# Two passes of eight sequences through four stages become one pass of sixteen

## The edit

The loop over parts is gone: a, l, b and m each run once, over sixteen sequences (128 steps in a, 16 full iterations in l and m, 8 groups in b). To make room, the tables of a are given back after it, `w.y` goes, and a local stack normalises its inputs itself, a pair of sequences at a time into two small buffers, and turns them pair by pair: pairs 0 and 1 into banks of their own in the first iteration, the later ones inside the iterations into the bank that the turned probabilities use (`PT`). One `Ln` and one `Exp` over all tiles give the inverse deviations where b used `Sqrt` and `reciprocal`, and a no longer makes them per tile for its output. In b, ScalarE copies the norms from PSUM to SBUF, and what waited for the bounds or products to be done with the bank waits for that copy. The first load brings all tokens, and the last stage only stores. `keep_clock` reads another table, and two of it are put ahead of the first turn in l and m.

```diff
-NB, QB = 2, 8
-PAIRS, PARTS = BATCH // NB, BATCH // QB
+NB, QB = 2, 16
+PAIRS = BATCH // NB
...
+        with ExitStack() as of_a:
+            def sb_a(name, shape):
+                return of_a.enter_context(nc.sbuf_tensor(name, shape, F32))
+
+            w.rope_a = sb_a("rope_a", [P, TPB, 2, DH])
+            w.wqkv_a = sb_a("wqkv_a", [P, QW + 2 * KW])
+            w.wo_a = sb_a("wo_a", [P, SLOTS, D])
+            w.bias_a = sb_a("bias_a", [P, TPB, HQ, T])
+            setup(nc, a, consts, w)
             attention_a(nc, w)
-            local_stack(nc, w, "l", finish=False)
-            attention_b(nc, w)
-            local_stack(nc, w, "m", finish=True)
-
-
-def parts_of_tiles(x):
-
-    return x.rearrange("(g b) (c p) d -> p g (b c) d", b=QB, p=P)
+        local_stack(nc, w, "l", finish=False)
+        attention_b(nc, w)
+        local_stack(nc, w, "m", finish=True)
+
+
+def tiles_of(x):
+
+    return x.rearrange("b (c p) d -> p (b c) d", p=P)
...
-            (w.x[:], w.x_tiles[:, 0:1]),
+            (w.x[:], w.x_tiles),
...
-                def inverse_std_out(i):
-                    t, at = divmod(i - 8, PER_TILE)
-                    if at != 0 or not 0 <= t < QT:
-                        return
-                    act.wait_ge(s["var2"], t + 1)
-                    nc.scalar.activation(ln_var2[:], mean_var2[:, t, 1:2], ACT.Ln, bias=w.eps_t[:, 0:1]).then_inc(s["ln_var2"], 1)
-                    act.wait_ge(s["ln_var2"], t + 1)
-                    nc.scalar.activation(rstd2[:, t:t + 1], ln_var2[:], ACT.Exp, scale=-0.5).then_inc(s["rstd2"], 1)
...
-                    st.wait(st.did(nc.vector.bn_stats(stats[:, t, 0, :], w.x[:, t, :])))
-                    nc.vector.bn_aggr(mean_var2[:, t, :], stats[:, t, 0, :]).then_inc(s["var2"], 1)
-
-                def normed_out(i):
-                    t, at = divmod(i - 9, PER_TILE)
-                    if at != 0 or not 0 <= t < QT:
-                        return
-                    dve.wait_ge(s["rstd2"], t + 1)
-                    st.did(nc.vector.tensor_scalar(w.y[:, t, :], w.x[:, t, :], mean_var2[:, t, 0:1], rstd2[:, t:t + 1],
-                                                   ALU.subtract, ALU.mult))
+                    layer_norm_stats(nc, dve, st, w, [t])
...
+        y = sb("y", [P, 2, 2 * TPB, D])
...
+        in_bank = lambda b: SC + b if b < 2 else PT
...
                 def turn_in(b):
+                    if not 0 <= b < QB // 2:
+                        return
+                    pe.wait_ge(s["y_norm"], b + 1)
+                    if b >= 2:
+                        pe.wait_ge(s["pT"], 8 * (b - 2) + 2)
                     for t in range(2 * TPB):
-                        ins = pe.transpose(ps[:, b, t * P:(t + 1) * P], w.y[:, b * 2 * TPB + t, :], w.ident[:])
+                        ins = pe.transpose(ps[:, in_bank(b), t * P:(t + 1) * P], y[:, b % 2, t, :], w.ident[:])
...
+                    if 2 <= j // 2 + 2 < QB // 2 and (j % 2, i, e) == (0, 1, 0):
+                        pe.wait_ge(s["y_lo"], j // 2 + 3)
+                        pe.wait_ge(s["y_hi"], j // 2 + 3)
...
-                for b in range(QB // 2):
-                    turn_in(b)
+                keep_clock(pe, w, ps[:, QK, :], 2)
+                turn_in(0)
                 keep_clock(pe, w, ps[:, QK, :], 2)
                 for t in range(LAST + 3):
                     project_values(job(t - 1, 1), 1)
                     variance(t - 2)
                     project(job(t, 0), 0)
                     if t == 0:
+                        turn_in(1)
                         keep_clock(pe, w, ps[:, FF, :], 2)
                     turn_probs(job(t - 1, 0), 0, 0)
                     turn_queries(job(t - 1, 1), 0)
...
                     project(job(t, 0), 1)
                     if t == 0:
                         keep_clock(pe, w, ps[:, FF, :], 3)
+                    if t >= 1:
+                        turn_in(t + 1)
...
+                nc.scalar.activation(w.ln_var[:], w.mean_var[:, :, 1], ACT.Ln, bias=w.eps_t[:, 0:1]).then_inc(s["ln_in"], 1)
+                act.wait_ge(s["ln_in"], 1)
+                nc.scalar.activation(w.rstd[:], w.ln_var[:], ACT.Exp, scale=-0.5).then_inc(s["rstd_in"], 1)
...
+                def normalise_in(b):
+                    if not 0 <= b < QB // 2:
+                        return
+                    if b == 0:
+                        dve.wait_ge(s["rstd_in"], 1)
+                    if b >= 2:
+                        dve.wait_ge(s["yT_ps"], b - 1)
+                    for i in range(2 * TPB):
+                        t = 2 * TPB * b + i
+                        ins = nc.vector.tensor_scalar(y[:, b % 2, i, :], w.x[:, t, :], w.mean_var[:, t, 0:1], w.rstd[:, t:t + 1],
+                                                      ALU.subtract, ALU.mult)
+                        if i < 2 * TPB - 1:
+                            st.did(ins)
+                    ins.then_inc(s["y_norm"], 1)
...
+                    if not finish:
+                        dve.wait_ge(s["x_done"], m - first_out + 1)
+                        layer_norm_stats(nc, dve, st, w, range(b, b + 2 * TPB))
...
-                        sp.dma_start(w.out_tiles[:, bass.ds(w.part, 1), tiles, :], w.x[:, tiles, :]).then_inc(s["stored"], 16)
-                        sp.wait_ge(s["stored"], 16 * (b + 1))
-                        sp.dma_start(w.x[:, tiles, :], w.x_tiles[:, 1:PARTS + 1][:, bass.ds(w.part, 1), tiles, :]
-                                     ).then_inc(s["loaded"], 16)
-                    sp.wait_ge(s["loaded"], 16 * (QB // 2))
+                        sp.dma_start(w.out_tiles[:, tiles, :], w.x[:, tiles, :]).then_inc(s["stored"], 16)
+                    sp.wait_ge(s["stored"], 16 * (QB // 2))
...
-                    pe.wait_ge(s["bounds"], min(g + 2, GROUPS))
+                    pe.wait_ge(s["norms"], min(2 * g + 3, 2 * GROUPS))
...
+                def normed(g, kind):
+                    if not 0 <= g < GROUPS:
+                        return
+                    act.wait_ge(s["norm_ps"], 2 * g + kind + 1)
+                    if g >= 1:
+                        act.wait_ge(s["bounds"] if kind == KEYS else s["prods"], g)
+                    nc.scalar.copy(norm[:, kind, :], ps[0:HB, X, :]).then_inc(s["norms"], 1)
...
-                    dve.wait_ge(s["norm_ps"], 2 * g + 1)
-                    keys = ps[0:HB, X, :].rearrange("p (b k) -> p b k", b=NB)
+                    dve.wait_ge(s["norms"], 2 * g + 1)
+                    keys = norm[:, KEYS, :].rearrange("p (b k) -> p b k", b=NB)
```

More of the change, by code:

```diff
@@ L190, in build @@
         w.mix_b = sb("mix_b", [P, PAIRS, 2, 2])
-        w.x, w.y = sb("x", [P, QT, D]), sb("y", [P, QT, D])
-        w.stats = sb("stats", [P, QT, 2, 6])
+        w.x = sb("x", [P, QT, D])
+        w.stats = sb("stats", [P, QT, 6])
         w.mean_var = sb("mean_var", [P, QT, 2])
[L195 to L201, removed]
-            attention_a(nc, w)
-            local_stack(nc, w, "l", finish=False)
-            attention_b(nc, w)
-            local_stack(nc, w, "m", finish=True)
-def parts_of_tiles(x):
-    return x.rearrange("(g b) (c p) d -> p g (b c) d", b=QB, p=P)
+        w.ln_var, w.rstd = sb("ln_var", [P, QT]), sb("rstd", [P, QT])
+        w.x_tiles, w.out_tiles = tiles_of(a["L0_attn_a_x"]), tiles_of(out)
+        with ExitStack() as of_a:
[6 more added lines that the diff above has]
+            setup(nc, a, consts, w)
+            attention_a(nc, w)
+        local_stack(nc, w, "l", finish=False)
[3 more added lines that the diff above has]
+    return x.rearrange("b (c p) d -> p (b c) d", p=P)
 def setup(nc, a, consts, w):
@@ L410, in keep_clock, with layer_norm_stats @@
     for _ in range(n):
-        pe.matmul(bank[:], w.ident[:], w.wqkv_a[:, 0:512], start=True, stop=True)
-def layer_norm_stats(nc, dve, st, w, tiles, src, s, done):
+        pe.matmul(bank[:], w.ident[:], w.wqkv_l[:, 0, 0:512], start=True, stop=True)
+def layer_norm_stats(nc, dve, st, w, tiles):
     for t in tiles:
-        k = st.did(nc.vector.bn_stats(w.stats[:, t, 0, :], src[:, t, :]))
+        k = st.did(nc.vector.bn_stats(w.stats[:, t, :], w.x[:, t, :]))
     st.wait(k)
     for t in tiles:
-        nc.vector.bn_aggr(w.mean_var[:, t, :], w.stats[:, t, 0, :]).then_inc(done, 1)
+        k = st.did(nc.vector.bn_aggr(w.mean_var[:, t, :], w.stats[:, t, :]))
+    return k
 def attention_a(nc, w):
@@ L429, in attention_a @@
         s = signals(nc, ctx, "a", "dve var ln_var rstd normed xT_ps xT proj v_ps v_sb rot_dve rot_pool turned_ps kT qT "
-                                  "scored shifted exps inverse probs pT_ps pT_d pT_a pv oT wo x_new var2 ln_var2 rstd2")
+                                  "scored shifted exps inverse probs pT_ps pT_d pT_a pv oT wo x_new")
         CH = QW // 2
@@ L447, in attention_a @@
         ln_var, rstd = sb("ln_var", [P, TPB]), sb("rstd", [P, QT])
-        ln_var2, rstd2 = sb("ln_var2", [P, 1]), sb("rstd2", [P, QT])
-        mean_var2 = sb("mean_var2", [P, QT, 2])
```

(104 more changed lines are left out.)

19 lines of the change are left out of this document (2 added, 17 removed).

## The program it belongs to

```python
# the four stages as the kernel orders them; LN is _layernorm without weights
x = x + attn_a(LN(x))              # 16 query heads, 4 key heads of 64, causal, bias per head, softmax, Wo
x = x + local_stack(LN(x))         # 2 layers: shift_token, 8 heads of 64, window 64, l2norm, xpos; gated gelu
x = x + attn_b(LN(x))              # tanh code of q and k, pairs of sequences rotated, products of norms
x = x + local_stack(LN(x))
# local layer
h = shift_token(x); q, k, v = split(h @ wqkv); q, k = rotary(l2norm(q)*qs, l2norm(k)*ks)
x = x + local_attention(q, k, v) @ wo
h = layernorm(shift_token(x)) @ w1 + b1; a, g = split(h); x = x + (a * gelu(g)) @ w2 + b2
```

## Baseline

| what | number |
|---|---|
| median of the runs | 2624.8 us |
| the profiled execution, own time and span | 2623.83 us and 2622.1 us |
| PE, DVE, ACT, POOL busy over the span | 2314.3, 1867.9, 1548.5, 1301.6 us |
| stretch 440 to 480 us (in l): PE, DVE, ACT, POOL busy | 38.56, 34.42, 27.40, 27.27 of 40 us |
| stretch 280 to 320 us (in a): PE, DVE, ACT, POOL busy | 38.70, 30.21, 27.40, 24.59 of 40 us |
| stretch 1320 to 1330 us (from m to the next turn's a): PE, DVE, ACT, POOL busy; PE clock | 3.37, 1.53, 0.00, 0.00 of 10 us; 0.50 |
| PE's wait in b for the key bounds before L1758 | 11.5 us in 6 waits |
| PE's wait in l, 660 to 770 us, for the residual add that empties the shared bank | 1.9 us in 2 waits |
| stores of 256 KB and loads of 256 KB in m, issue to landing | 2.3 and 2.7 us |

### One profiled run, no edit

One profiled execution on the slowest core, in us unless ns is written; L12 is line 12 of the kernel. 1 busy time (PEld: TensorE's weight loads), 2 busy tenths in 40 slices (PEclk: granted clock), 3 DMA queues, 4 the chain that ended last, 5 costly groups with the idle time before them and its releaser, 6 DMA issues. The chain is left out here.

```text
span 2622.1 us, 51737 instructions
## 1 busy us (share of the span) xinstructions
PE 2314.3 (88%) x18488; PEld 1342.7 (51%) x18488; DVE 1867.9 (71%) x4383; ACT 1548.5 (59%) x3769; POOL 1301.6 (50%) x1090
## 2 busy tenths in 40 slices
PE   2999988999879789999769999799998797899996
PEld 1566655656533245565436666455655332455653
DVE  6777767888744568888547777688886355788873
ACT  2666655666637446766426667467665463566662
POOL 0565646666610047666326566466664000666661
PEclk9999999999989899999979999999999898999997
DMA  3000000000000000000000000000000000000000
GB/s 118 1 1 1 1 1 1 2 1 2 1 1 1 1 1 1 2 1 10 17 10 1 1 1 1 1 2 1 2 1 1 1 1 1 1 2 1 2 9 25
DMA packets 17849, 15.31 MB, mean 6 GB/s; under 512 B 3322, under 2 KB 15796, under 8 KB 17588
## 3 DMA queue, kind: packets, MB, share of 16 engines
q1 hardware_dynamic: 17588, 11.92, 1.5%
HBM read 9.82 MB, written 2.10 MB: 5 GB/s over the span
## 5 line engine op out<-in xcount | busy, mean ns | idle before, releaser
L873 POOL TENSOR_TENSOR a_pr<-a_ex,a_inv 128x512 f32<-128x512 f32 x256 | 260.9, 1040 | 97.7 <-DVE a_inv L787 97.6
L691 ACT ACTIVATE a_ex<-a_sc,a_neg_max 128x256 f32<-128x256 f32 x512 | 255.8, 502 | 39.9 <-DVE a_neg_max L776 38.6
L856 POOL TENSOR_TENSOR a_qk<-a_r 128x512 f32<-128x512 f32 x80 | 101.9, 1274 | 248.8 <-DVE a_r L753 248.8
L1564 POOL TENSOR_TENSOR l_pr<-l_pr,l_inv 128x512 f32<-128x512 f32 x128 | 132.2, 1040 | 145.0 <-DVE l_inv L1405 144.8
L1564 POOL TENSOR_TENSOR m_pr<-m_pr,m_inv 128x512 f32<-128x512 f32 x128 | 132.3, 1040 | 144.4 <-DVE m_inv L1405 144.2
L776 DVE CUSTOM_DVE_ANT_0 a_sc<-a_ps,bias_a 128x256 f32<-128x256 f32 x512 | 193.3, 415 | 0.0
L1532 POOL TENSOR_TENSOR l_qk<-l_r 128x1024 f32<-128x1024 f32 x64 | 150.7, 2355 | 72.3 <-PE l_ps L989 34.3
L1532 POOL TENSOR_TENSOR m_qk<-m_r 128x1024 f32<-128x1024 f32 x64 | 150.8, 2356 | 69.7 <-PE m_ps L989 34.3
L1827 ACT ACTIVATE b_hidden<-b_ps,b_b 128x1024 f32<-128x1024 f32 x128 | 139.2, 1111 | 57.7 <-PE b_ps L1701 57.0
L1268 ACT ACTIVATE l_pr<-l_ps,l_neg_max 128x128 f32<-128x128 f32 x512 | 144.1, 378 | 14.5 <-DVE l_neg_max L1396 14.0
L1268 ACT ACTIVATE m_pr<-m_ps,m_neg_max 128x128 f32<-128x128 f32 x512 | 144.1, 378 | 14.5 <-DVE m_neg_max L1396 14.0
(11 more groups left out here) (286 smaller groups left out, 5969.1 us busy)
## 6 DMA issues: line engine op xcount, KB each, us to landing
out<-x SPq DMA_DIRECT2D x8, 256.0 KB, 2.3
x<-in_x_and_one_part_more SPq DMA_DIRECT2D x8, 256.0 KB, 2.7
wqkv_l<-in_L_ffn_wqkv SPq DMA_DIRECT2D x1, 1536.0 KB, 7.4
w_l<-in_L_ffn_w SPq DMA_DIRECT2D x1, 682.0 KB, 9.6
wqkv_a<-in_L_attn_a_Wq SPq DMA_DIRECT2D x1, 512.0 KB, 4.4
wo_l<-in_L_ffn_wo SPq DMA_DIRECT2D x1, 512.0 KB, 8.4
wo_a<-in_L_attn_a_Wo SPq DMA_DIRECT2D x4, 128.0 KB, 2.8
setup_signed<-const_signed_a SPq DMA_DIRECT2D x1, 256.0 KB, 3.1
```

The source lines that it names most:

```text
L691: nc.scalar.activation(ex[:, i % 2, k, e, :], sc[:, i % 2, k, e, :], ACT.Exp, bias=neg_max[:, i % 2, k, e:e + 1], scale=-1.0, accum_out=to ...
L873: nc.gpsimd.tensor_tensor(pr[:, u % 4], ex[:, i % 2, k], inv[:, i % 2, k, :].unsqueeze(2).broadcast_to((P, 2, T)), ALU.mult).then_inc(s["p ...
L1564: nc.gpsimd.tensor_tensor(pr[:, n % 2, e], pr[:, n % 2, e], inv[:, n % 2, e, :].unsqueeze(2).broadcast_to((P, 4, P)), ALU.mult).then_inc(s ...
```

## A guess before measuring

It took TensorE to be busy nearly all the time mid-stage, VectorE close behind, with engines waiting in a chain at the ends; 2624.8 - 194 + 20 + 4 - 18 = 2437 us, stated as 2432, range 2398 to 2470.

## Measured

Run time went down by 6.0%.

The changed kernel takes 2467.1 us (median of 4 runs, 2461.95 to 2472.1) against 2624.1 us before (4 runs): a ratio of 0.9399, 95% interval 0.9371 to 0.9427, or 157 us less. The forecast was 2432 us with a range of 2398 to 2470; the measured time lies 3 us inside the upper end of that range.

A forecast was written before the change was run, and what follows sets the result against it.

The forecast's parts named there:

- That one set of ends goes: All four stages: starts and ends are paid once instead of twice, repeating work left alone, saving 194 us.
- The size of the ends: Stage time left over beside the repeating work: 34 us in a, 51 in l, 46 in b, 63 in m, 194 in all.
- The stated 2432 us: Whole kernel: forecast time given as 2432 us after a sum of 2437, range 2398 to 2470.
- Input turns inside the pipeline: l and m: 14 pairs turned inside at about 2 us each, 28 us, less some 8 from the starts: 20 us added.
- A larger first load: Kernel start: the larger first load may add 4 us.
- The shared bank of b freed sooner: b: copied norms free the PSUM bank before the bounds (11.5 us in 6 waits); part of 18 us in favour.
- the rest of 18 us: Beside the freed bank: b's tail loses its normalisation and the last reload goes; 18 us in favour all together.
- The way to a slower kernel: l and m: added waits and VectorE work stretch all 32 iterations by over 7 us, about 2640 us; chance of slower 0.02.

## Looking back

### Why the prediction was right, and its gain 35 us too large

The main cause of the gain is that the four stages start and empty once and not twice. With the changed kernel's stages run twice over eight sequences, and nothing else put back, it took 2598.2 us against 2467.1; by the ratios to the kernel before (0.9885 and 0.9399), 128 of the 157 us gained are this. In these ends TensorE waits in a chain with VectorE and ScalarE. Between the two profiled executions, which differ by 145 us, it was idle for 58 us more with the stages run twice and ran clock-keeping matmuls for 55 us more; its other matmuls, the same in number, took 32 us longer, for in the ends it was granted half its speed, 1.2 GHz, part of the time: 74 matmuls between l and b took 49.9 us at a mean granted clock of 0.62 and 42.0 us at 0.88. The Trainium skill, "TensorE: Matmul & The Clock Gate", Part 1, says that the unthrottled speed is something TensorE has to earn by being busy; the traces agree, with the low clock (0.50 from 1320 to 1330 us before) where TensorE had little to do (3.37 us busy of 10). How much of the 128 us the clock makes by itself was not measured. Of the other 29 us, the copy of b's norms from PSUM to SBUF is worth about 15 (below); the rest was not told apart.

Point by point:

- **That one set of ends goes: right.** The forecast put the repeating work at 288 us (a), 344 (l), 112 (b) and 344 (m) for eight sequences and called the rest of each stage its ends, 194 us in all.
- **The size of the ends: the step that failed.** The repeating work was taken too small, and so the ends too large. A period was taken as the mean over a run that holds quick intervals at its border, or the run was taken as it stood. In a, the time between the first and the last scores of eight sequences was spread over all steps, but the first sequence takes 33.2 us there, the second to the seventh about 37.4 each, and the last less again. In l, the mean of 42.4 us between centrings (one per iteration) was rounded up to 43, though it mixes four intervals of 42.7 us, one of 44.1, one of 45.7 and an emptying one of 35.8, and a longer run has more of 45.7. In b, the 112 us begin with a group of 25.1 us, where the next takes 30.9. What the change adds is full iterations. They measured: a, (601.4 - 62.1) - (299.9 - 58.5) = 298 us for eight sequences more, by the turns of its inputs in the two kernels; l and m, (1409.5 - 750.3) - (744.7 - 447.8) = 362 us for eight iterations more, by their centrings, of which 5 x 1.8 = 9 us are input turns, so 353; b, 4 x 30.1 = 120 us for four groups with the norms left in PSUM, as they were before, at the full clock. That is 10 + 9 + 9 + 8 = 36 us more repeating work than forecast, and so 158 us of ends and not 194. With 158 the forecast's own sum is 2624.8 - 158 + 20 + 4 - 18 = 2473 us, against 2467.1 measured. That the range still held the time, by 3 us, owes more to its width than to this term.
- **The stated 2432 us.** It is 5 us below the forecast's own sum of 2437, and no reason is given for the step.
- **Input turns inside the pipeline, 2 us per pair and 20 us in all: about right.** An iteration with one takes 44.5 us and without one 42.7, so 1.8 us, and five such intervals in each of l and m make 18 us. The start of l did not get shorter by the turns that left it, as the forecast counted: from a's first input turn to l's first centring it took 688.2 us, and 16 sequences of a at 37.24 us leave 92 us of it, against 389.3 less 8 of them, 91 us, before. That the new chain of normalising and turning the first pair took up that room is likely, but was not shown. With all eight pairs turned ahead of the first iteration the kernel took 2471.1 us, the same within the intervals: the place of the turns hardly matters here.
- **A larger first load, 4 us: about right.** a's first input turn starts at 62.1 us and not at 58.5; in two other runs that load all tokens at once it starts at 60.4 and 61.0.
- **The shared bank of b freed sooner, with the rest of 18 us: right in kind.** With the norms left in PSUM the changed kernel took 2484.0 us, so the copy by ScalarE is worth about 15 us. TensorE no longer waits 1.9 us a group for the bounds; and the clock, which was 0.90 to 0.96 in five of six groups with that wait, stays at full speed in the same stretch with the copy.
- **The way to a slower kernel, 7 us more in each of 32 iterations: did not come.** The iterations without an input turn were unchanged, 42.7 and 45.7 us. (7 us in 32 iterations are 224 us, which on the forecast's sum makes 2661 us and not 2640.)

What stays open: the 158 us are an estimate from the traces, and the 128 us were measured on the changed kernel, whose ends differ (nothing is reloaded, and the inputs and norms go the new way); which of these differences makes the gap was not tested. The traces do not say which part of an iteration's work makes 45.7 out of 42.7 us (in the longer ones a finished pair is turned back, and the last layer's second feed-forward product has another form). And m's last stretch took 27.1 us in the profiled execution after and 37.3 before, at mean clocks of 0.90 and 0.59, with a reload gone as well; the two were not told apart.

### What to carry to other kernels

Where a pipelined stage runs several times over parts of the data, price the merge by the ends: take the period of the full iterations alone, from starts in the middle of the longest run and for each kind of iteration, and call ends only what is left. A mean that includes filling or emptying iterations makes the ends look too large; here that was 36 of 194 us, about the whole miss. A short copy on an engine with room, which frees a shared PSUM bank before the slower readers are through, can be worth more than the wait that it saves: here a group lost 1.1 us by the wait at the full clock (30.1 against 29.0 us) and up to 3.1 us more where the clock was lower as well (33.2 us at 0.90).

### What was not expected of the hardware

With one wait of 1.9 us in each group of about 30 us, where the changed kernel has one of 0.8 us, the clock came down in most groups. In b with the norms left in PSUM, groups of the same 235 matmuls took 33.2 us at a granted 0.90, 30.1 at full clock and 31.1 at 0.96, one after the other, so that repeating work lost its even period; with the shorter wait, each group took 29.0 us at 1.00.

The same end of a stage differed by 8 us between two passes of one execution (49.9 us at a granted 0.62 and 42.0 at 0.88), with the same instructions on TensorE, VectorE and GpSimd, and with TensorE idle for nearly the same time in both (14.3 and 14.8 us).
